# Decoder layer on 8 cores: a new order of steps on every engine, and one first load for the columns and the latent weights

## The edit

Every engine's list of steps is put in another order, and `BANKS` is made anew for it. On TensorE the first batch row's latent comes ahead of its queries; expert pairs 1, 1 to 1, 3 move behind the last weighted sum of cross-attention. VectorE's list follows: the experts of row 1 come later, and for row 3 the router is ahead of row 2's merge. The latent weights (128 KB) move from a load of their own into `columns` (85.5 KB before), which is now the first load; the queries' weights go from first to fourth. VectorE copies 14 of the 48 turns of cross-attention, where it copied 6; of self-attention it has 4 of 16 in both.

```diff
--- before.py
+++ after.py
...
-TAKEN_SELF = "vaaaavaavvaaaaaa"
-TAKEN_CROSS = "aaaaavavvaaaaaaaaavaavvaaaaaaaaaaaaaaaaaaaaaaaaa"
-
-CONSTANTS = ("columns", "latent", "queries", "keys", "causal", "kv", "outs", "bias_rows", "alibi0", "alibi1", "alibi2",
+TAKEN_SELF = "aaavavaaavaaaava"
+TAKEN_CROSS = "aavaavvvvaaaavaaaaavaaaavaaaaavaavavaaaavavvaaaa"
+
+CONSTANTS = ("columns", "queries", "keys", "causal", "kv", "outs", "bias_rows", "alibi0", "alibi1", "alibi2",
...
-           "router": HALF * EXPERTS, "iota": EXPERTS, "own": 2}
-
-
-def decoder_kernel(nc, x, x_turned, ctx_turned, columns, w_first, w_keys, w_outs, w_kv, bias_rows, w_staged, causal, alibi,
+           "router": HALF * EXPERTS, "iota": EXPERTS, "own": 2, "latent": HALF * LATENT2}
+
+
+def decoder_kernel(nc, x, x_turned, ctx_turned, columns, w_queries, w_keys, w_outs, w_kv, bias_rows, w_staged, causal, alibi,
...
-        eye_f, bkd_col, bq_col, bk_col, bv_col, xbq_col, xbk_col, xbv_col, rw, iota8, own = (
+        eye_f, bkd_col, bq_col, bk_col, bv_col, xbq_col, xbk_col, xbv_col, rw, iota8, own, wkd = (
             columns_sb[:, at[n]:at[n] + COLUMNS[n]] for n in COLUMNS)
         rw = rw.rearrange("p (g e) -> p g e", e=EXPERTS)
+        wkd = wkd.rearrange("p (g l) -> p g l", l=LATENT2)
         eye_b = sb("eye_b", [P, P], BF16)
         causal_b = sb("causal_b", [T, QCOLS], BF16)
...
-        w_first_sb = sb("w_first_sb", [P, HALF, LATENT2 + C])
-        wkd, wq = w_first_sb[:, :, 0:LATENT2], w_first_sb[:, :, LATENT2:LATENT2 + C]
+        wq = sb("wq", [P, HALF, C])
...
-            def load_latent():
-                const("latent", wkd, w_first[:, :, 0:LATENT2])
-
             def load_queries():
-                const("queries", wq, w_first[:, :, LATENT2:LATENT2 + C])
+                const("queries", wq[:], w_queries)
 
...
-                (load_queries,), (load_xT, 0), (load_latent,), (load_columns,), (load_keys,), (load_xT, 1),
-                (load_causal,), (load_ctx, 0), (load_kv,), (load_xT, 2), (load_xT, 3), (load_outs,),
-                (load_bias_rows,), (load_x, 0), (load_ctx, 1), (load_alibi, 0), (load_x, 1), (load_alibi, 1),
-                (load_alibi, 2), (load_x, 2), (load_alibi, 3), (load_ctx, 2), (load_x, 3), (stage_weights, 0),
...
+                (load_columns,), (load_xT, 0), (load_keys,), (load_queries,), (load_xT, 1), (load_causal,),
+                (load_ctx, 0), (load_kv,), (load_xT, 2), (load_xT, 3), (load_outs,), (load_bias_rows,),
...
             def latent(b):
                 if b == 0:
-                    awaited(pe, "latent")
+                    awaited(pe, "columns")
                 pe.wait_ge(xT_loaded[b], 16)
                 contracted(take(("lat", b), s["lat_sb"], b + 1)[:, 0:T], lambda g: wkd[:, g, :],
...
-                (queries_self, 0), (latent, 0), (keys_self, 0), (values_self, 0), (latent, 1), (queries_self, 1),
+                (latent, 0), (keys_self, 0), (values_self, 0), (queries_self, 0), (latent, 1), (queries_self, 1),
...
-                (scores_cross, 3, 3), (weighted_cross, 3, 1, 0), (weighted_cross, 3, 1, 1),
-                (weighted_cross, 3, 1, 2), (experts_pair, 1, 1), (turned_cross, 3, 2, 0), (turned_cross, 3, 2, 1),
-                (turned_cross, 3, 2, 2), (experts_pair, 1, 2), (weighted_cross, 3, 2, 0), (x2_turned, 2),
-                (turned_cross, 3, 3, 0), (weighted_cross, 3, 2, 1), (turned_cross, 3, 3, 1), (experts_pair, 1, 3),
-                (router, 2), (turned_cross, 3, 3, 2), (weighted_cross, 3, 2, 2), (weighted_cross, 3, 3, 0),
-                (weighted_cross, 3, 3, 1), (weighted_cross, 3, 3, 2), (out_cross_turned, 3), (experts_pair, 2, 0),
-                (att_cross_turned, 3), (out_cross, 3), (experts_pair, 2, 1), (experts_pair, 2, 2), (x2_turned, 3),
-                (experts_pair, 2, 3), (router, 3), (experts_pair, 3, 0), (experts_pair, 3, 1),
-                (experts_pair, 3, 2), (experts_pair, 3, 3),
+                (latent, 0), (keys_self, 0), (values_self, 0), (queries_self, 0), (latent, 1), (queries_self, 1),
...
+                (scores_cross, 0, 0), (values_cross, 1, 2), (out_self, 1), (scores_cross, 0, 1),
+                (turned_self, 2, 2), (turned_cross, 0, 0, 0), (turned_self, 2, 3), (turned_cross, 0, 0, 1),
+                (scores_self, 3), (turned_cross, 0, 0, 2), (x1_turned, 1), (weighted_cross, 0, 0, 0),
+                (weighted_cross, 0, 0, 1), (turned_cross, 0, 1, 0), (queries_cross, 1), (turned_cross, 0, 1, 1),
+                (weighted_cross, 0, 0, 2), (turned_cross, 0, 1, 2), (weighted_cross, 0, 1, 0),
+                (weighted_cross, 0, 1, 1), (scores_cross, 0, 2), (weighted_cross, 0, 1, 2), (weighted_self, 2),
+                (turned_self, 3, 0), (turned_self, 3, 1), (out_self_turned, 2), (scores_cross, 0, 3),
+                (keys_cross, 2, 0), (turned_cross, 0, 2, 0), (turned_self, 3, 2), (keys_cross, 2, 1),
+                (turned_cross, 0, 2, 1), (turned_self, 3, 3), (turned_cross, 0, 2, 2), (weighted_cross, 0, 2, 0),
+                (turned_cross, 0, 3, 0), (weighted_self, 3), (turned_cross, 0, 3, 1), (weighted_cross, 0, 2, 1),
+                (turned_cross, 0, 3, 2), (weighted_cross, 0, 2, 2), (weighted_cross, 0, 3, 0),
+                (weighted_cross, 0, 3, 1), (scores_cross, 1, 0), (weighted_cross, 0, 3, 2), (att_self_turned, 2),
+                (out_self_turned, 3), (values_cross, 2, 0), (out_cross_turned, 0), (out_self, 2),
+                (scores_cross, 1, 1), (att_cross_turned, 0), (turned_cross, 1, 0, 0), (att_self_turned, 3),
+                (values_cross, 2, 1), (turned_cross, 1, 0, 1), (x1_turned, 2), (out_cross, 0),
+                (turned_cross, 1, 0, 2), (queries_cross, 2), (turned_cross, 1, 1, 0), (scores_cross, 1, 2),
+                (turned_cross, 1, 1, 1), (x2_turned, 0), (weighted_cross, 1, 0, 0), (turned_cross, 1, 1, 2),
+                (weighted_cross, 1, 0, 1), (weighted_cross, 1, 0, 2), (scores_cross, 1, 3), (router, 0),
+                (keys_cross, 3, 0), (turned_cross, 1, 2, 0), (weighted_cross, 1, 1, 0), (scores_cross, 2, 0),
+                (turned_cross, 1, 2, 1), (keys_cross, 3, 1), (turned_cross, 1, 2, 2), (experts_pair, 0, 0),
+                (scores_cross, 2, 1), (turned_cross, 1, 3, 0), (weighted_cross, 1, 1, 1), (turned_cross, 1, 3, 1),
+                (weighted_cross, 1, 1, 2), (turned_cross, 1, 3, 2), (scores_cross, 2, 2),
+                (weighted_cross, 1, 2, 0), (weighted_cross, 1, 2, 1), (weighted_cross, 1, 2, 2),
+                (weighted_cross, 1, 3, 0), (weighted_cross, 1, 3, 1), (weighted_cross, 1, 3, 2),
+                (turned_cross, 2, 0, 0), (scores_cross, 2, 3), (out_cross_turned, 1), (turned_cross, 2, 0, 1),
+                (experts_pair, 0, 1), (att_cross_turned, 1), (turned_cross, 2, 0, 2), (experts_pair, 0, 2),
+                (turned_cross, 2, 1, 0), (out_self, 3), (experts_pair, 0, 3), (turned_cross, 2, 1, 1),
+                (values_cross, 2, 2), (turned_cross, 2, 1, 2), (values_cross, 3, 0), (weighted_cross, 2, 0, 0),
+                (x1_turned, 3), (turned_cross, 2, 2, 0), (weighted_cross, 2, 0, 1), (queries_cross, 3),
+                (turned_cross, 2, 2, 1), (weighted_cross, 2, 0, 2), (turned_cross, 2, 2, 2), (scores_cross, 3, 0),
+                (weighted_cross, 2, 1, 0), (turned_cross, 2, 3, 0), (weighted_cross, 2, 1, 1),
                 (weighted_cross, 2, 1, 2), (turned_cross, 2, 3, 1), (weighted_cross, 2, 2, 0),
+                (turned_cross, 2, 3, 2), (scores_cross, 3, 1), (weighted_cross, 2, 2, 1),
+                (weighted_cross, 2, 2, 2), (weighted_cross, 2, 3, 0), (weighted_cross, 2, 3, 1),
+                (weighted_cross, 2, 3, 2), (turned_cross, 3, 0, 0), (values_cross, 3, 1), (scores_cross, 3, 2),
+                (turned_cross, 3, 0, 1), (values_cross, 3, 2), (out_cross_turned, 2), (scores_cross, 3, 3),
+                (turned_cross, 3, 0, 2), (weighted_cross, 3, 0, 0), (turned_cross, 3, 1, 0),
+                (weighted_cross, 3, 0, 1), (weighted_cross, 3, 0, 2), (turned_cross, 3, 1, 1), (out_cross, 1),
+                (att_cross_turned, 2), (turned_cross, 3, 1, 2), (weighted_cross, 3, 1, 0),
+                (weighted_cross, 3, 1, 1), (turned_cross, 3, 2, 0), (weighted_cross, 3, 1, 2),
+                (turned_cross, 3, 2, 1), (out_cross, 2), (x2_turned, 1), (turned_cross, 3, 2, 2),
+                (weighted_cross, 3, 2, 0), (turned_cross, 3, 3, 0), (weighted_cross, 3, 2, 1),
+                (turned_cross, 3, 3, 1), (router, 1), (x2_turned, 2), (turned_cross, 3, 3, 2),
+                (weighted_cross, 3, 2, 2), (weighted_cross, 3, 3, 0), (weighted_cross, 3, 3, 1),
+                (weighted_cross, 3, 3, 2), (router, 2), (experts_pair, 1, 0), (out_cross_turned, 3),
+                (experts_pair, 1, 1), (att_cross_turned, 3), (experts_pair, 1, 2), (out_cross, 3),
+                (experts_pair, 1, 3), (experts_pair, 2, 0), (experts_pair, 2, 1), (x2_turned, 3),
```

(130 more changed lines are left out.)

138 lines of the change are left out of this document (15 added, 123 removed), and 64 rows, old and new, of the table BANKS.

## What the kernel has to compute

```python
x = _layernorm(x + attn(x))          # x: (32, 112, 256), 16 heads of 16
x = _layernorm(x + xattn(x, ctx))    # ctx: (32, 375, 256)
x = _layernorm(x + ffn(x))

# attn: q = x @ Wq + bq; lat = gelu(x @ Wkd + bkd); lat = lat[..., :64] + lat[..., 64:]
#       k, v = split(lat @ Wku + bku); causal softmax(q k^T / 4) v; @ Wo + bo
# xattn: q = x @ Wq + bq; k, v = split(ctx @ Wkv + bkv)
#       softmax(q k^T / 4 + alibi) v; @ Wo + bo
# ffn:  probs = softmax(x @ router_w.T); top 2 of 8
#       sum over the two of (x @ expert_weights[e] + prob) * weight
```

## The kernel as it stood

| what | value |
|---|---|
| time, median of 3 runs | 166.46 us (164.88 to 169.21) |
| the profiled execution's own time | 165.81 us |
| span in the profile, slowest core (core 1) | 164.0 us (all cores 159.6 to 164.0) |
| TensorE busy | 150.1 us, 92% |
| VectorE busy | 107.1 us, 65% |
| ScalarE busy | 100.3 us, 61% |
| GpSimd busy | 31.4 us, 19% |
| chain that ended last | TensorE 76%, DMA 9%, ScalarE 5%, issue 4% |
| TensorE's waits that the profile names | 1.9 us for q_s, 1.4 us for the warm-up's tile, seven more of 0.8 us or less |

### One profiled run, no edit

How to read it: one execution, slowest core, us unless ns; L and a number is a source line. 1 busy time by engine, 2 the same in 40 slices (tenths; PEclk the granted TensorE clock), 3 DMA queues, 4 the chain that set the end, 5 groups by cost and what they waited for, 6 DMA issues and landing times.

```text
span 164.0 us, 4075 instructions; the slowest of 8 cores (159.6 to 164.0 us)
## 1 busy us (share of the span) xinstructions
PE 150.1 (92%) x1456; PEld 108.4 (66%) x1456; DVE 107.1 (65%) x348; ACT 100.3 (61%) x225; POOL 31.4 (19%) x50
## 2 busy tenths in 40 slices
PE   6669989999998989999999999999999999889940
PEld 2457767688867667677656667787666676667720
DVE  1021832887868887496686576758866684678892
ACT  3030486773879799899868499297678876410100
POOL 8000101102018602640010004011102010131311
PEclk9965999999999999999999999999999999999998
DMA  3799999600290080000000000000100000010000
GB/s 98 171 288 220 242 228 226 151 4 0 43 335 7 9 326 22 0 0 4 2 0 4 0 2 4 0 4 0 30 0 4 0 4 0 0 32 4 25 5 28
DMA packets 4660, 10.34 MB, mean 63 GB/s; under 512 B 512, under 2 KB 2672, under 8 KB 4640
## 3 DMA queue, kind: packets, MB, share of 16 engines
q1 hardware_dynamic: 4640, 10.08, 22.9%
HBM read 9.62 MB, written 0.46 MB: 61 GB/s over the span
## 4 chain that ended last, share of the span: by engine, by line
PE 76%; DMA 9%; ACT 5%; issue 4%; DVE 2%; SPq 2%; POOL 1%; POOLq 0%; ACTq 0%; DVEq 0%
PE bank L361 19%; PE bank L517 13%; PE bank L368 11%; PE bank L530 8%; PE bank L507 7%; DMA w_stage<-in_w_staged_dram 5%; DMA columns_sb<-in_columns_dram 4%; PE bank L437 3%; PE bank L349 2%; PE bank L355 2%; PE bank L427 2%; PE bank L423 2%; PE bank L404 2%; PE bank L448 2%; PE bank L558 2%
## 5 line engine op out<-in xcount | busy, mean ns | idle before, releaser
L918 DVE CUSTOM_DVE_ANT_0 lowered_x<-bank,alibi_sb 112x375 f32<-112x375 f32 x64 | 31.5, 545 | 8.2 <-PE bank L507 7.6
L731 ACT ACTIVATE probs_x<-lowered_x,nmax_x 112x375 f32<-112x375 f32 x64 | 35.1, 601 | 0.9 <-DVE nmax_x L918 0.9
L646 ACT ACTIVATE probsT_x<-bank 128x448 f32<-128x448 f32 (+1 forms) x42 | 22.4, 542 | 13.4 <-PE bank L517 13.0
L517 PE MATMUL bank<-columns_sb,probs_x 112*128 112x112 f32 (+1 forms) x192 | 27.9, 270 | 0.9 <-ACT probsT_x L646 0.4
L517 PEld LDWEIGHTS bank<-columns_sb,probs_x 112*128 112x128 f32 (+1 forms) x192 | 21.6, 156 | 8.6 <-issue 5.4
L1096 POOL TENSOR_TENSOR rstd<-veps,minus_half 112x1 f32<-112x1 f32 x12 | 6.7, 561 | 54.9 <-DVE veps L886 54.9
L530 PE MATMUL bank<-probsT_x,v_x 128*32 128x112 f32 (+1 forms) x384 | 15.1, 266 | 0.0
L507 PE MATMUL bank<-k_x,q_x 32*112 32x375 f32 x128 | 14.4, 519 | 0.1
L368 PE MATMUL bank<-wexp_hi,x2T_lo 128*112 128x512 f32 x32 | 13.6, 425 | 0.0
L850 DVE TENSOR_REDUCE nmax_s<-bank 112x4 f32<-112x448 f32 x16 | 9.1, 617 | 6.6 <-PE bank L427 6.6
L1005 DVE SCALAR_TENSOR_TENSOR acc<-bank,coefficients,acc 112x256 f32<-112x256 f32 x20 | 8.8, 479 | 6.1 <-PE bank L368 5.8
(11 more groups left out here) (107 smaller groups left out, 250.6 us busy)
## 6 DMA issues: line engine op xcount, KB each, us to landing
alibi_sb<-in_alibi_dram SPq DMA_DIRECT2D x4, 656.2 KB, 17.4
w_stage<-in_w_staged_dram SPq DMA_DIRECT2D x4, 512.0 KB, 5.6
ctxT<-in_ctx_turned_dram SPq DMA_DIRECT2D x4, 375.0 KB, 5.8
w_outs_sb<-in_w_outs_dram SPq DMA_DIRECT2D x1, 768.0 KB, 9.0
xwkv<-in_w_kv_dram SPq DMA_DIRECT2D x1, 512.0 KB, 7.5
xT<-in_x_turned_dram SPq DMA_DIRECT2D x4, 112.0 KB, 6.6
x_in<-in_x_dram SPq DMA_DIRECT2D x4, 112.0 KB, 12.0
out_dram<-y SPq DMA_DIRECT2D x4, 112.0 KB, 1.8
```

Source lines behind the costliest of these rows:

```text
L517: mm = pe.transpose(dst[0:kn, r * T:(r + 1) * T], probs_x[quad % 2][:, r, k0:k0 + kn], eye_f[0:T, 0:T])
L646: return nc.scalar.activation(dst, src, ACT.Copy)
L731: nc.scalar.activation(probs_x[quad % 2][:, r, :], lowered_x[quad % 2][:, r, :], ACT.Exp, bias=nmax_x[:, quad % 2, r:r + 1], scale=-1.0).t ...
L918: nc.vector.tensor_tensor_reduce(out=lowered_x[quad % 2][:, r, :], in0=held["sx", b, j, r][0:T, 0:KEYS], in1=alibi_sb[:, STRIPS * j + r, : ...
```

## A guess before measuring

TensorE was taken to bound the kernel, with time to save at the two ends or in its own steps. 1.0 + 1.2 - 0.6 = 1.6 us, plus some clock luck, took 166.46 to about 164.4 us; range 161.0 to 167.8.

## On the chip

Faster: a run takes 3.1% less time than it did.

The changed kernel took 160.60 us (median of 4 runs, 159.42 to 161.52), the kernel before 166.19 us beside it. The ratio is 0.9685, 95% interval 0.9587 to 0.9783: faster, by 5.2 us by that ratio. The forecast was 164.4 us, with a range of 161.0 to 167.8. The profile of the changed kernel is of its fastest execution (159.42 us), that of the kernel before of one at 165.81 us.

What follows compares the result with a forecast made beforehand.

Steps and rivals of the forecast that it cites:

- the head: Start of the kernel, up to the first scores: new load order brings the first scores about 1 us earlier; credited 1.0 us.
- the end: TensorE's 1.5 us idle between 142 and 151.5 us: three more expert pairs fill most of it; credited 1.2 us.
- TensorE's own steps: Cross-attention: turns right behind a weighted sum go from 16 to 20, at 0.15 us each; a cost of 0.6 us.
- luck in the clock: At the head: some luck in TensorE's clock, added to the 1.6 us sum without a size of its own.
- The copies: Cross-attention: eight more copies of about 0.54 us move to VectorE, which has room on average; no term in the sum.
- the way to a slower kernel: VectorE's copies delay score banks, TensorE waits half a microsecond for most; late expert sums outlast TensorE: 170 us. Over 2% slower: 0.13.

## Looking back

### Why the prediction was wrong: the right way, but well under half the size

The kernel became 5.2 us faster, 160.60 us against 166.19 (ratio 0.9685, 0.9587 to 0.9783); 164.4 us was forecast, and the time lies under the range. The main cause has two halves. Behind the first scores, TensorE's new list, together with VectorE's and ScalarE's new lists, runs almost without waits: from the first scores to its last matmul (the body) TensorE needed 138.4 to 139.0 us on the eight cores, against 141.8 to 144.2 us before. With only the old head put back it kept 138.3 to 138.8 us, and the kernel took 162.75 us (ratio 0.9880, 0.9801 to 0.9959), 2.0 us under the kernel before. The other half is the head, with the new loads and a shorter stretch at half the clock: about 3 us on top of the new order, by the two ratios. The intervals are too wide to say which half is the larger.

The forecast added 1.0 us for the head and 1.2 us for the end, took off 0.6 us for TensorE's own steps, and so had 1.6 us; luck in the clock made it 2.1. Between the two profiles TensorE's end came 6.3 us earlier (157.71 to 151.41): 3.1 us at the head, 1.5 us at the end, 0.9 us of waits in the middle and 0.8 us of own steps. So the step that failed most is the size of the head, and next to it the sign of the own steps. These 6.3 us are more than the 5.2 us of the times, as the changed kernel's profile is of its fastest execution.

- **The head: right way, a third of the size.** It was put at 1.0 us, by the bytes that stand ahead of the keys, and the clock was left to luck. On the slowest cores of the two profiles the first scores start 3.07 us earlier (15.73 to 12.66 us). The first keys start at 6.99 us, as soon as their weights have landed, and no longer at 9.76 us, behind the columns' landing at 8.64 us and the queries that VectorE formed from them. And the clock, which was priced at nothing firm: on the slowest core before, it was 0.50 from 10 to 14 us behind 4.25 us of idle time, so the steps up to the scores ran at half speed. Five idle matmuls put into that idle time, with the old loads, moved the slowest core's first scores to 12.81 us. At full clock the new loads are worth 0.7 to 1.7 us, an estimate from the first scores with these five matmuls (11.2 to 12.8 us) and those of the changed kernel's five cores without a slow stretch (10.5 to 11.1 us). So 1.0 us was a fair price for the loads, and the rest goes with the clock: in the changed kernel the slow stretch is missing on five cores and over by 12 us on the others. But the head's gain does not always reach the end: alone in the old order it gave 0.7 us (ratio 0.9956, 0.9906 to 1.0005), and on the slowest core of that profile a new wait of 1.22 us, behind the experts' weights, took most of the 1.5 us that the first scores had gained.
- **The end: right size, wrong reason.** 1.2 of 1.5 us of idle time were credited, because three expert pairs now stand behind the last weighted sum; by the lists it is four. All 1.5 us did go. But with three of them moved in the kernel before, TensorE waited 2.25 us where the pairs had been and kept 0.76 us at the end. Its clock fell to 0.50 on six of the eight cores, and the kernel took 171.11 us (ratio 1.0399). In the changed kernel the pairs are gone from the middle too, and no such waits stand there; which of the other moves fills their place was not separated.
- **TensorE's own steps: wrong sign.** Four more turns behind weighted sums were to cost 0.6 us. Between the two profiles the body became 3.2 us shorter; 2.4 us of it are waits that the profile names (3.2 us down to 0.8), and the other 0.8 us are the steps themselves with the gaps between them. The count of one kind of neighbour did not stand for the list; which steps became cheaper was not separated.
- **The copies: taken for a risk, were a condition.** Eight more copies on VectorE were called room on average, and the way to a slower kernel. With the 8 given back to ScalarE, the changed kernel lost everything: 166.37 us (ratio 1.0058, 1.0004 to 1.0112), with 4.2 us of waits of TensorE for ScalarE's copies on one core. With the same 8 moved to VectorE under the old lists, TensorE waited for VectorE's copies and the kernel took 181.04 us; a core at full clock lost 9.7 us from the first scores to TensorE's end. So, as far as these runs go, share and order work only together; the fear was right for the old order and wrong for the new. Not separated is how much of either loss comes from the places that these two runs gave the copies.
- **Two waits left out.** 0.9 us of waits at 52.6 and 61.4 us, for a turn's copy and for probabilities, both ScalarE's, went as well. The forecast held that TensorE hardly waits there, and gave them nothing.

The Trainium skill, "Perfetto Trace Analysis", section "Optimizing Scalar/DVE Operations", says that some operations can be done by either engine, and that giving some of VectorE's to ScalarE may make sense where VectorE is saturated. Here neither engine was: before, ScalarE was busy for 61% of the span and VectorE for 65%, and the work went to VectorE. The runs agree that the choice of engine matters, but only where the lists make room for it.

### What to carry to other kernels

Where engines run fixed lists in order, a step's price is what the waiting engine loses at that place, not its length and not its engine's mean load: the same 8 copies on VectorE were worth 5 us in one set of lists, and cost nearly 10 us in another. So read idle time per stretch, ask for each filler what it covers, and do not credit a moved filler with the idle time that it meets without charging the idle time that it leaves. At a start with waits, price the idle time twice, once as itself and once as the slow stretch that stood behind it in the kernel before, on seven of the eight cores. And see which execution a profile is of: the fastest of a kernel shows more gain than its median time.

### What the runs showed of the hardware that was not expected

The clock fell behind short waits, and not on every core. In the kernel with only the three expert pairs moved, TensorE of core 2 was busy for 7.75 of 10 us (130 to 140 us) and had waits of 0.51, 1.02 and 0.72 us; from 140 to 146 us its granted clock was 0.50. All eight cores have these waits. Six fell to 0.50 at some point between 133 and 140 us, and two stayed up, at a mean of 0.995 over the run. The Trainium skill, "TensorE: Matmul & The Clock Gate", Part 1, has two states, 1.2 GHz for an idle engine and 2.4 GHz for a busy one. The 0.50 and 1.00 of these windows agree with the two levels; that the lower one needs an idle engine does not hold here, with 7.75 of 10 us busy.

A clock of 1.00 at the start of a profile may be no reading at all. With the new head alone, core 0's window from 6 to 8 us reads 1.00 while its first keys take 1.19 us; in the changed kernel the same four matmuls take 0.70 us. The clock records of that core's trace begin only at 10.33 us, and a window ahead of the first record reads 1.00. The steps tell the clock: 8 matmuls of the queries take 1.82 us ahead of that time, and 8 of the same kind 1.06 us behind it. From the new head alone, a window and the timeline, then the changed kernel's core 0:

```profile
6.00:8.00 2.00, 1.13 (x5) 1.13 (x6) 0.00 (x0) 0.10 (x1) 0.00 (x0) 1.00 0.95 244
...
6.87 1.19 PE L401 MATMUL bank<-latT,wku 128*128 128x112 f32 x4 [1.23 <-DMA wku<-in_w_keys_dram]
...
8.71 1.82 PE L358 MATMUL bank<-xT,wq 128*128 128x112 f32 x8
...
10.81 1.06 PE L358 MATMUL bank<-xT,wq 128*128 128x112 f32 x8
```

```profile
6.23 0.70 PE L401 MATMUL bank<-latT,wku 128*128 128x112 f32 x4 [0.96 <-DMA wku<-in_w_keys_dram]
```

The same page says, in the section "Seeing it yourself", that clock events in a trace have been observed to be unreliable. Here no event is shown to be wrong, it is the state ahead of the first one that is missing; either way the length of a known step is the better witness.
